# A language-model tower on one core: tiled products in the small attention, logits as extra columns, id rows broadcast by DMA, and the last normalisation of the rows on GpSimd

## Chip, core and metric

One core of a Trainium2 chip. The metric is the device time of one launch in microseconds (us). The engines are TensorE (PE, with its weight loads as PEld), VectorE (DVE), ScalarE (ACT), GpSimd (POOL) and SyncE (SP, which here issues the DMAs). Each runs its own list of instructions in order; they meet only at semaphores.

## What is computed

Token ids of 64 x 128 go through an embedding with grid positions, two attention blocks and two mixtures of experts, each applied to the normalised running row `h` and added to it. The part that matters most here is the last layer; it is cut to its core:

```python
x = layernorm(h)                                   # h: 64 x 128 x 128
y = layernorm(x, ln1_g, ln1_b)
q, k, v = ((y @ w + b).reshape(64, 128, 8, 16) for w, b in ((wq, bq), (wk, bk), (wv, bv)))
attn = softmax(einsum('bqhd,bkhd->bhqk', q, k) / 4.0, axis=-1)
ctx = einsum('bhqk,bkhd->bqhd', attn, v).reshape(64, 128, 128)
x = x + ctx @ wo + bo
moe_out = moe(layernorm(x, ln2_g, ln2_b), router_w, router_b, w1, b1, w2, b2)  # top 2 of 8, with a capacity
return h + x + moe_out
```

One tile of 128 rows is one sequence, with 8 heads of 16 columns. The two nested normalisations of a row of `h` are made from one mean and one variance: two scales per row give `x` and `y`.

## The kernel before

The tokens are 64 tiles (`nb`) of 128 rows and 128 columns, which stay in SBUF (`H`). Six phases follow each other, with a barrier of all engines between them (`finish`, `enter`): A, the first attention; B, the first mixture of experts; C, a state-space layer; D, the small attention; E, the routing of tokens to the 8 experts of the last layer; and then the experts on 71 sorted tiles. The work that the change touches is in the start, A, D and E.

**Start.** DVE works out three id rows per tile (token, row, column). SP writes them to DRAM (`ids_rows`) and reads them back into three partitions of `idrow` (L477), behind a long list of other loads; `fb2` and `b2` follow on the same queue.

**A** (`step(j, par)` on every engine, one tile per step). PE runs the scores (L1519), then `matmul(D[0:96, 128:256], spread, idrow[0:3, j+5])` (L1524), which copies the three id rows of tile j+5 to 32 partitions each. DVE compares that with a key column to get a one-hot tile (L1044), and PE multiplies it with the table (L1546). All this is five tiles ahead of the scores.

**D** (`attend(j, par)` on every engine, one tile per step, each engine working on several tiles in a step, in the order of its own code). Per tile:
- DVE: `stats` of the row of H (mean and variance, L1023 and L1025); POOL turns them into two scales (an addition, a power of -0.5 at L646, a product); DVE writes the normalised row `n2` (L1229) and the residual row into `named` (L1231); POOL adds a bias to `named` (L660).
- PE transposes `n2`, ACT copies it out (L1458), PE makes q, k, v (L1702 to L1704) in bank `A[1]`, ACT evacuates them (L1434 to L1436).
- DVE and POOL each mask k for four heads (`km`, L1243 and L653): the rows of the other heads are zero, so that one product of 128 rows by 512 columns gives the scores of four heads (L1710, two products into `C[0]` and `C[1]`). Each half waits for the exponentials of the same half of the tile before.
- DVE takes the maxima of four heads (L1221) and scales them (L1224); ACT takes exponentials per head (L1419). PE transposes the probabilities (L1739), ACT copies them out (L1427), and PE multiplies each head's with its values and a column of ones (L1731, 17 columns), so that the sums come with the context. DVE takes the reciprocal of the 8 sums (L1265) and scales the context (L1268).
- PE transposes the context, multiplies it with `ao` (L1716), DVE adds it to `named` (`x2`, L1257) and takes statistics; POOL adds `x2` to H (L664) and makes the scales; ACT writes the normalised row twice, into `n3` (L1442) and `named` (L1443); PE transposes `n3` and multiplies it with the router's weights (L1718), DVE adds the router's bias (L1250).

`run_steps` writes the first and last steps out and loops over the others, four to a pass. A wait in one engine's list holds everything behind it in that list. The order on DVE in a step is: `n2` and `named` of tile j+3, statistics of j+4, maxima of the first half, `km`, maxima of the second half, logits of j-7, `x2` of j-4 with statistics, context of j-2.

**E** (`routing`) works on whole tables of 64 x 8 values per partition on DVE, one instruction after another with a drain between.

Of the kernel before, what the change touches and what calls it, by code (L numbers as in the profile page):

```python
# [11 lines left out]
ALU = mybir.AluOpType  # L12
# [3 lines left out]
P = 128  # L16
# [33 lines left out]
def constants(nb):  # L50
# [16 lines left out]
        "head_of_row": (i[:, None] // DK == np.arange(HEADS)[None, :]) * 1.0,  # L67
# [7 lines left out]
    spread = np.zeros((P, TABLE_ROWS))  # L75
    for r in range(3):
        spread[r, 32 * r:32 * r + 32] = 1.0
    parts["spread"] = spread
# [40 lines left out]
def build(nc, io, out, nb, where):  # L119
# [7 lines left out]
    with ExitStack() as ctx:  # L127
# [62 lines left out]
        def room(*shape):  # L190
# [6 lines left out]
            if len(shape) == 3:  # L197
# [39 lines left out]
        zeroed, ids_ready, ids_placed = sem("zeroed"), sem("ids_ready"), sem("ids_placed")  # L237
        a_prep_pe, a_prep_dve = sem("a_prep_pe"), sem("a_prep_dve")

        bc_done, oh_ready, em_done, em_evac = (  # L240
            sem("bc_done"), sem("oh_ready"), sem("em_done"), sem("em_evac"))
# [30 lines left out]
        (d_mv1, d_rs1, d_n2, d_qkv, d_qv, d_km0, d_km1, d_pv, d_ctx, d_x2, d_lg, d_mv3, d_rs3, d_hadd, d_n3) = (  # L272
            sem(f"d_{n}") for n in ("mv1", "rs1", "n2", "qkv", "qv", "km0", "km1", "pv", "ctx", "x2", "lg", "mv3",
                                    "rs3", "hadd", "n3"))
# [3 lines left out]
        d_based = sem("d_based")  # L278
# [87 lines left out]
        aq, ak, av, ao = room(P), room(P), room(P), room(P)  # L366
        router_w, router_b = room(MOE_E), room(MOE_E)
# [3 lines left out]
        km, pts2 = room(HEADS, P), room(HEADS, P)  # L371
        prob2 = room(2, HEADS, P)
        vals = room(4, HEADS, DK + 1)
        turned = room(3, P)
        qT, n2, x2, n3 = room(2, P), room(2, P), room(2, P), room(2, P)
        kT, ctxs, bv_all, be2_all = (room(P) for _ in range(4))
        assert used[0] <= raw_end
        mva, mvc, va2, rs2x, mr2x = piece(2), piece(2), piece(2), piece(2), piece(2)
        rsc, mrc, vc, rctx = piece(1), piece(1), piece(1), piece(HEADS)
        sta, stc = piece(6), piece(6)  # L380

        used[0] = 512
# [40 lines left out]
        D_STEPS = dict(first=-4, last=nb + 6, loop_from=8, loop_to=nb - 5, unroll=4)  # L423
# [19 lines left out]
        def _(sp):  # L443
# [33 lines left out]
            sp.dma_start(idrow[0:3, :, :], ids_rows).then_inc(ids_placed, 16)  # L477
# [45 lines left out]
        def _(pool):  # L523
# [110 lines left out]
            pool.memset(vals[:, :, :, DK:DK + 1], 1.0)  # L634
            pool.drain()

            def attend(j, par):
                if on(j + 4):


# [317 lines left out]
        def _(dve):  # L958
# [258 lines left out]
            def attend(j, par):  # L1217
# [16 lines left out]
                if on(j + 4):  # L1234
                    wait(dve, d_rs1, j + 4, own=True)
                    stats(sta, mva, H[:, at(j + 4), :]).then_inc(d_mv1, 1)
# [582 lines left out]
```

## Time and profile before

| | us |
|---|---|
| median of 3 runs | 1976.01 |
| lowest, highest | 1974.94, 1979.14 |
| the profiled execution | 1976.2 |
| its span, first to last instruction | 1974.4 |

| engine | busy us | share of the span |
|---|---|---|
| PE | 1706.4 | 86% |
| DVE | 1340.9 | 68% |
| ACT | 1186.6 | 60% |
| POOL | 1025.4 | 52% |

The shares are means over phases with different limits, so they say little by themselves. The mean granted clock of TensorE was 0.931 of full speed. Phase A lasts from about 50 to 690 us of the span, B to about 1165, C to 1240, D to 1655, E to about 1700; the scatter of the rows and the experts fill the rest. A timeline row gives start, duration, engine, line, operation, the tile written and read, shapes and count; what stands in brackets is idle time of the engine just before and what ended it. A group row gives busy time and the mean of one instruction.

### The profile page before, as it was taken

Reading aid. Unit: us, or ns where it says so; the run is one execution under the profiler, and the core shown is the slowest. Engines: PE = TensorE matmul, PEld = TensorE weight load, DVE = VectorE, ACT = ScalarE, POOL = GpSimd, SP = SyncE. Lnnn points to the kernel's source line nnn. Section 1 sums busy time; section 2 is a strip of 40 time slices with the busy share of each in tenths; the row PEclk is TensorE's granted clock in tenths of the full one; section 3 lists DMA queues with packets and bytes.
Section 4 is the critical chain, followed back from the end, with each engine's and each line's share of the span. In section 5 each row is a group of like instructions: output and inputs, shape, how many; then the busy total and the mean of one; then the engine's idle time right before and its main releaser. Section 6 shows DMA issues by size and latency. Waiting matters only on the chain.

```text
span 1974.4 us, 43647 instructions
## 1 busy us (share of the span) xinstructions
PE 1706.4 (86%) x10679; PEld 1421.0 (72%) x10680; DVE 1340.9 (68%) x3793; ACT 1186.6 (60%) x3430; POOL 1025.4 (52%) x1789
## 2 busy tenths in 40 slices
PE   3999999999999949999999968799999994208887
PEld 2899999999999837777777746477778773207776
DVE  6777777777777686777777756688887775204443
ACT  0666666666666626777777742488888883104554
POOL 2455555555555324444444430477777772574555
PEclk7999999999999959999999979799999996558999
DMA  3000000000000090000000000000000003103330
GB/s 136 1 0 0 0 0 0 0 0 0 0 0 0 2 162 1 1 0 0 0 0 0 0 6 0 1 12 11 11 11 11 11 11 96 34 30 48 48 47 17
DMA packets 53554, 34.85 MB, mean 18 GB/s; under 512 B 10403, under 2 KB 49471, under 8 KB 53367
## 3 DMA queue, kind: packets, MB, share of 16 engines
q1 hardware_dynamic: 41226, 27.99, 6.2%
q0 software_dynamic: 12272, 6.22, 2.4%
q8 instruction: 22, 0.36, 0.1%
q14 instruction: 34, 0.28, 0.0%
HBM read 19.00 MB, written 17.86 MB: 19 GB/s over the span
## 4 chain that ended last, share of the span: by engine, by line
PE 48%; issue 12%; DVE 11%; POOLq 10%; DVEq 7%; POOL 5%; ACT 4%; DMA 1%; ACTq 1%; SPq 1%
PE bank L292 19%; PE bank L1532 6%; PE bank L1556 6%; PE bank L1519 6%; PE bank L1564 3%; ACT bank L1361 3%; DVE parts L1121 3%; POOL sorted_x L678 2%; POOLq L538 2%; POOLq L647 2%; DVEq L1284 2%; POOLq L668 1%; POOLq L645 1%; DVEq L1289 1%; PE bank L1524 1%
## 5 line engine op out<-in xcount | busy, mean ns | idle before, releaser
L292 PE MATMUL bank<-parts 128*128 128x512 f32 x2304 | 596.6, 404 | 15.6 <-DVE parts L1121 4.0
L292 PEld LDWEIGHTS bank<-parts 128*128 128x128 f32 x2304 | 416.4, 190 | 140.8 <-DVE parts L1121 61.1
L613 POOL TENSOR_TENSOR parts<-arena,parts 128x512 fp32r<-128x512 f32 x128 | 164.7, 1287 | 223.7 <-ACT parts L1354 223.7
L1361 ACT ACTIVATE bank<-bank,vecT 128x512 f32<-128x512 f32 x256 | 169.5, 662 | 109.0 <-PE bank L292 106.8
L1322 ACT ACTIVATE arena<-bank,small 128x128 f32<-128x128 f32 x512 | 179.8, 377 | 81.3 <-DVE small L1040 81.3
L1329 ACT ACTIVATE arena<-bank 128x512 f32<-128x512 f32 x128 | 76.5, 597 | 152.1 <-PE bank L292 147.2
L1419 ACT ACTIVATE arena<-bank,small 128x128 f32<-128x128 f32 x512 | 146.0, 368 | 26.1 <-issue 18.3
L690 POOL DMA_INDIRECT out<-arena x71 | 110.1, 1551 | 83.1 <-DVE arena L1300 79.7
L1132 DVE TENSOR_TENSOR bank<-bank,arena 128x512 f32<-128x512 f32 x128 | 89.3, 697 | 83.8 <-ACT bank L1361 83.7
L1485 ACT ACTIVATE arena<-bank,arena 128x128 f32<-128x128 f32 x284 | 81.0, 369 | 84.9 <-PE bank L1776 84.9
L1532 PE MATMUL bank<-arena 128*128 128x128 f32 x1024 | 130.8, 281 | 0.9 <-ACT arena L1315 0.9
L537 POOL TENSOR_SCALAR small<-small 128x1 f32<-128x1 f32 x192 | 43.0, 224 | 166.9 <-DVE small L1025 161.7
L539 POOL TENSOR_TENSOR small<-small,neg_half 128x1 f32<-128x1 f32 x192 | 112.8, 587 | 29.4 <-issue 17.2
L1710 PE MATMUL bank<-arena 128*128 128x512 f32 x256 | 125.1, 612 | 3.1 <-DVE arena L1243 2.3
L1556 PEld LDWEIGHTS bank<-arena 128*128 128x128 f32 x1024 | 124.2, 192 | 4.9
L1532 PEld LDWEIGHTS bank<-arena 128*128 128x128 f32 x1024 | 119.2, 192 | 9.5 <-issue 1.1
L1519 PE MATMUL bank<-arena 128*128 128x128 f32 x1024 | 124.8, 275 | 0.0
L1556 PE MATMUL bank<-arena 128*128 128x128 f32 x1024 | 124.6, 275 | 0.0
L1731 PEld LDWEIGHTS bank<-arena 128*128 128x128 f32 x1024 | 119.4, 192 | 1.6 <-issue 1.3
L1731 PE MATMUL bank<-arena 128*128 128x17 f32 x1024 | 119.0, 259 | 0.8 <-ACT arena L1427 0.8
L1519 PEld LDWEIGHTS bank<-arena 128*128 128x128 f32 x1024 | 119.4, 192 | 0.0
L1322 ACT ACTIVATION_READ_ACCUMULATOR arena<-bank,small 128x1 f32 x512 | 111.0, 217 | 0.0
(341 smaller groups left out, 3883.2 us busy)
## 6 DMA issues: line engine op xcount, KB each, us to landing
sorted_x<-empty SPq DMA_DIRECT2D x1, 4579.5 KB, 39.0
arena<-sorted_x SPq DMA_DIRECT2D x71, 64.5 KB, 1.8
out<-big SPq DMA_DIRECT2D x16, 256.0 KB, 2.3
big<-in_L_ffn_w SPq DMA_DIRECT2D x1, 2048.0 KB, 9.3
con<-in_constants SPq DMA_DIRECT2D x1, 1731.5 KB, 8.8
out<-arena POOLq DMA_INDIRECT x71
sorted_x<-wide,arena POOLq DMA_INDIRECT x64, 2.3
arena<-in_L_ffn_W SPq DMA_DIRECT2D x1, 1023.0 KB
```

The lines of the kernel that those rows point to most:

```text
L292: last = eng.matmul(dst, lhs[a], rhs[b], start=start and k == 0, stop=stop and k == 2)
L539: return pool.tensor_tensor(out, ve, neg_half[:], ALU.pow)
L613: pool.tensor_tensor(hid_lo[:, c % 4], hid[:, (c // 2) % 2], hid_hi[:, c % 4].bitcast(F32), ALU.subtract).then_inc(lo_even, 1)
L690: pool.indirect_dma_start(out.rearrange("b t d -> (b t) d"), bass.IndirectOffsetOnAxis(ap=tile_token[:, n:n + 1], axis=0), tile_y[:, n, :] ...
L1322: last = act.activation(prob[:, c, :], C[h][:, k * P:k * P + P], ACT.Exp, bias=negm[:, c:c + 1], scale=SCALE, accum_out=rsum[:, c:c + 1])
L1361: act.activation(ring[c % 4][:], ring[c % 4][:], ACT.Gelu, bias=fb1[:, c:c + 1]).then_inc(gelu_done, 1)
L1419: last = act.activation(prob2[:, par % 2, c, :], C[h][:, k * P:k * P + P], ACT.Exp, bias=negm[:, c:c + 1], scale=DK ** -0.5)
L1519: last = pe.matmul(C[h][:, k * P:k * P + P], wq[:, c, :], gws[:, c, :], start=True, stop=True)
L1532: last = pe.matmul(E[:, 0:P], pts[:, c, :], us[:, (par + 1) % 2, c, :], start=c == 0, stop=c == HEADS - 1)
L1556: last = pe.matmul(A[h][:, k * P:k * P + P], wv[:, c, :], xws[:, c, :], start=True, stop=True)
L1710: pe.matmul(C[h][:], qT[:, par % 2], half(km, h), start=True, stop=True).then_inc(d_s, 1)
L1731: last = pe.matmul(D[:, h * (DK + 1):(h + 1) * (DK + 1)], pts2[:, h, :], vals[:, (par - 2) % 4, h, :], start=True, stop=True)
```

## The change

- Start and A: SP reads each id row back 32 times, into 96 partitions, in six DMAs: three for the first 8 tiles (`ids_placed`), three for the others (`ids_rest`). The product with `spread` (L1524) goes; DVE's one-hot instruction reads `idrow` in SBUF.
- D, scores: q and k are cut into two halves of 64 rows (4 heads). Four products of 64 rows by 256 columns take the place of two of 128 by 512; products of the two halves alternate, and each half writes its own bank. They wait for both halves of the exponentials. One `km` instruction on DVE, which reads k in PSUM, masks for all heads; POOL's and ACT's parts in this go.
- D, context: `vals` holds each head's 16 columns beside 16 zeros; eight products with 32 columns each write 32 partitions of the transposed context. The sums now come from the exponentials (`accum_out`). DVE takes reciprocals of them, each written 16 times to make 128 columns (`rinv2`), PE transposes that, ACT copies it out, and DVE multiplies the context with it while it evacuates (`ctxT`).
- D, normalisation: the scales come for four tiles at once, with statistics taken seven tiles ahead; POOL makes the residual row from `n2` with `ratio`, adds the bias, and at the end normalises the rows (`shifted`), which ACT did.
- Logits: `router_w` is appended to `av` and to `ao` as 8 columns, and the two parts are put together in E by seven instructions on whole tables. The preparation of D computes the constants for it.

The core of the diff:

```diff
+            for first, last, placed in ((0, 8, ids_placed), (8, nb, ids_rest)):
+                for k in range(3):
+                    sp.dma_start(idrow[32 * k:32 * k + 32, first:last, :],
+                                 ids_rows[k, first:last, :].partition_broadcast(32)).then_inc(placed, 16)
...
 POOL, attend:
+                if par == 0 and on(j + 4):
+                    wait(pool, d_n2, j + 4, own=True)
+                    wait(pool, d_mv1, j + 8, own=True)
+                    pool.tensor_scalar(va2[:, :, 0], mva[:, :, 1], LN_EPS, None, ALU.add)
+                    pool.tensor_scalar(va2[:, :, 1], mva[:, :, 1], 1 + LN_EPS, LN_EPS ** 2, ALU.mult, ALU.add)
+                    pool.drain()
+                    pool.tensor_tensor(rs2x, va2, neg_half[:].unsqueeze(2).broadcast_to([P, 4, 2]), ALU.pow)
+                    pool.drain()
+                    pool.tensor_tensor(mr2x, rs2x[:, :, 1], mva[:, :, 0], ALU.mult)
+                    pool.tensor_tensor(s12, rs2x[:, :, 0], rs2x[:, :, 1], ALU.mult)
+                    pool.drain().then_inc(d_rs1, 4)
+                    pool.tensor_tensor(ratio[:, b], s12, va2[:, :, 1], ALU.mult)
+                    pool.drain()
                 if on(j + 2):
+                    wait(pool, d_n2, j + 3, own=True)
+                    pool.tensor_tensor(scaled[:, par % 2], n2[:, par % 2], ratio[:, at(j + 2)].broadcast_to([P, P]), ALU.mult)
                     pool.drain()
+                    pool.tensor_tensor(named[:, at(j + 2), 0:P], scaled[:, par % 2].unsqueeze(1), ctx_bias.unsqueeze(1), ALU.add).then_inc(d_based, 1)
+                if on(j - 3):
+                    wait(pool, d_x2, j - 2, own=True)
+                    pool.tensor_tensor(rows, rows, named[:, at(j - 3), 0:P], ALU.add).then_inc(d_hadd, 1)
+                if par == 2 and on(j - 3):
+                    wait(pool, d_mv3, j - 2, own=True)
...
+                if on(j - 6):
+                    pool.tensor_tensor(shifted.unsqueeze(1), row, rsc[:, k:k + 1].unsqueeze(2).broadcast_to([P, 1, P]), ALU.mult)
+                    pool.drain()
+                    pool.tensor_tensor(row, shifted.unsqueeze(1), mrp[:, k:k + 1].unsqueeze(2).broadcast_to([P, 1, P]), ALU.subtract)
...
 DVE, attend:
+                if on(j - 1):
+                    wait(dve, d_exp, 2 * j)
+                    wait(dve, d_t3, j + 2)
+                    dve.reciprocal(rinv2[:, (par + 1) % 2].rearrange("p (h n) -> p h n", n=DK),
+                                   rsum2[:, (par + 1) % 2].unsqueeze(2).broadcast_to([P, HEADS, DK])).then_inc(d_rinv, 1)
                 if on(j + 3):
+                    wait(dve, d_rs1, j + 7 - k)
                     wait(dve, d_t3, j + 2)
+                    wait(dve, d_based, j + 2)
+                    dve.tensor_scalar(n2[:, (par + 1) % 2].unsqueeze(1), H[:, at(j + 3), :], rs2x[:, k, 1:2], mr2x[:, k:k + 1],
+                                      ALU.mult, ALU.subtract).then_inc(d_n2, 1)
+                if on(j + 1):
+                    wait(dve, d_s, 2 * j)
+                    wait(dve, d_qkv, j + 2)
+                    dve.scalar_tensor_tensor(km[:, (par + 1) % 2], A[1][:, P:2 * P].unsqueeze(1).broadcast_to([P, 4, P]), bk_col,
+                                             const("head_in_half").unsqueeze(2).broadcast_to([P, 4, P]), ALU.add, ALU.mult)
+                    dve.tensor_copy(direct[:, at(j + 1), :], A[1][:, 3 * P:3 * P + MOE_E].unsqueeze(1))
+                    dve.drain().then_inc(d_km, 1)
                 if on(j):
                     largest(0)
                     largest(1)
...
+                if on(j + 7):
+                    stats(sta[:, k], mva[:, k], H[:, at(j + 7), :]).then_inc(d_mv1, 1)
...
+                    dve.tensor_tensor(ctxT[:, par % 2], D[:, 0:P], turned[:, 1, :], ALU.mult).then_inc(d_ctx, 1)
...
 ACT, attend:
                         last = act.activation(prob2[:, par % 2, c, :], C[h][:, k * P:k * P + P], ACT.Exp, bias=negm[:, c:c + 1],
+                                              scale=DK ** -0.5, accum_out=rsum2[:, par % 2, c:c + 1])
...
 PE, attend:
                 if on(j):
                     wait(pe, d_qv, j + 1)
+                    wait(pe, d_exp, 2 * j)
+                    for k in range(2):
+                        for h in range(2):
+                            m = slice(64 * h, 64 * h + 64)
+                            last = pe.matmul(C[h][:, 256 * k:256 * k + 256], qT[m, par % 2],
+                                             km[m, par % 2, 2 * k:2 * k + 2, :].rearrange("p h k -> p (h k)"), start=True, stop=True)
...
+                    for o in range(2):
+                        for t in range(4):
+                            last = pe.matmul(D[32 * t:32 * t + 32, 0:P], vals[:, (par - 2) % 4, 2 * t + o, :], pts2[:, 2 * t + o, :],
+                                             start=o == 0, stop=o == 1)
```

## Rows read from the trace of the kernel before

**Rows 1.** Windows of two stages: us, busy (instructions) per engine, clock

```profile
core 0: us, PE busy (x) PEld busy (x) DVE busy (x) ACT busy (x) POOL busy (x), PEclk, DMA share, GB/s
100.00:650.00 550.00, 550.00 (x4069) 508.46 (x4068) 434.22 (x1320) 344.73 (x1210) 280.91 (x715) 1.00 0.00 0
1340.00:1640.00 300.00, 294.51 (x2034) 237.86 (x2032) 236.25 (x733) 258.33 (x795) 230.32 (x482) 0.99 0.04 11
```

**Rows 2.** Timeline of PE, two steps of stage A: start, us, line, shape

```profile
632.22 1.95 PE L1519 MATMUL bank<-arena 128*128 128x128 f32 x16
634.10 0.45 PE L1524 MATMUL bank<-wide,con 3*96 x2
...
642.23 1.95 PE L1519 MATMUL bank<-arena 128*128 128x128 f32 x16
...
651.67 1.95 PE L1519 MATMUL bank<-arena 128*128 128x128 f32 x16
```

**Rows 3.** Timeline of SP and of PE at the start

```profile
27.79 0.24 SPq L477 DMA_DIRECT2D wide<-ids_rows  x1
...
33.51 0.71 PE L1524 MATMUL bank<-wide,con 3*96 3x128 f32 x2 [5.24 <-DMA wide<-ids_rows]
```

**Rows 4.** Timeline of PE: first, middle and last score product of stage D

```profile
1255.27 1.19 PE L1710 MATMUL bank<-arena 128*128 128x512 f32 x1 [2.30 <-DVE arena L1243]
...
1404.30 1.88 PE L1710 MATMUL bank<-arena 128*128 128x512 f32 x4
...
1633.62 0.60 PE L1710 MATMUL bank<-arena 128*128 128x512 f32 x1
```

**Rows 5.** Timeline of ACT: exponentials of stage A, then of D

```profile
404.12 0.37 ACT L1322 ACTIVATE arena<-bank,small 128x128 f32<-128x128 f32 x1 [1.31 <-DVE small L1040]
...
406.78 0.24 ACT L1322 ACTIVATION_READ_ACCUMULATOR arena<-bank,small 128x1 f32 x1
...
1499.66 1.14 ACT L1419 ACTIVATE arena<-bank,small 128x128 f32<-128x128 f32 x4 [0.29 <-DVE small L1224]
1500.68 0.51 ACT L1458 ACTIVATE arena<-bank 128x384 f32<-128x384 f32 x1
```

**Rows 6.** DVE groups by shape over the span: busy us, mean ns

```profile
L1072 DVE RECIPROCAL small<-small 128x4 f32<-128x4 f32 x128 | 21.7, 169 | 0.0
...
L780 DVE RECIPROCAL arena<-arena 128x64 f32<-128x64 f32 x1 | 0.6, 553 | 0.1
```

**Rows 7.** Timeline of DVE in stage D, most of a step

```profile
1508.59 0.34 DVE L1229 TENSOR_SCALAR arena<-big,small 128x128 f32 x1
...
1509.96 0.69 DVE L1221 TENSOR_REDUCE small<-bank 128x4 f32<-128x512 f32 x1
1510.80 0.17 DVE L1224 TENSOR_SCALAR small<-small 128x4 f32<-128x4 f32 x1
1510.91 0.69 DVE L1243 TENSOR_TENSOR arena<-arena,con 128x512 f32<-128x512 f32 x1
...
1512.73 0.29 DVE L1257 TENSOR_TENSOR arena<-bank,wide 128x128 f32<-128x128 f32 x1
1513.18 0.29 DVE L1023 BATCH_NORM_STATS2 small<-arena 128x6 f32<-128x128 f32 x1 [0.16 <-issue]
1513.55 0.18 DVE L1025 BATCH_NORM_AGGREGATE small<-small 128x2 f32<-128x6 f32 x1
```

**Rows 8.** Timeline of DVE in stage A: the factor before an exponential

```profile
403.92 0.17 DVE L1040 TENSOR_SCALAR small<-small 128x4 f32<-128x4 f32 x1
```

**Rows 9.** POOL groups by shape over the span: busy us, mean ns

```profile
L646 POOL TENSOR_TENSOR small<-small,neg_half 128x2 f32<-128x2 f32 x64 | 48.0, 750 | 10.3 <-issue 8.7
...
L664 POOL TENSOR_TENSOR big<-big,arena 128x128 f32 x52 | 23.6, 455 | 0.1
...
L644 POOL TENSOR_SCALAR small<-small 128x1 f32<-128x1 f32 x64 | 14.1, 220 | 4.0
...
L626 POOL TENSOR_TENSOR rstd<-rstd,neg_half 128x64 f32<-128x64 f32 x1 | 10.6, 10565 | 0.1
```

**Rows 10.** A DVE group of the routing stage: busy us, mean ns

```profile
L789 DVE TENSOR_TENSOR arena<-arena 128x512 f32<-128x512 f32 x2 | 1.4, 692 | 0.2
```

More of the change, by code:

```diff
@@ L421, in build @@
         ffn_b1 = io["L0_ffn_b1"].rearrange("e f -> (e f)")
[L423 removed]
+        D_STEPS = dict(first=-7, last=nb + 5, loop_from=8, loop_to=nb - 9, unroll=4)
         def run_tiles(eng, step):
@@ L771, in over_experts, with over_rows @@
                 return t.unsqueeze(2).broadcast_to([P, nb, MOE_E])
+            def over_rows(t):
+                return t.unsqueeze(1).broadcast_to([P, nb, MOE_E])
+            dve.tensor_tensor(direct, direct, over_experts(ratio), ALU.mult)
+            dve.tensor_tensor(cmp, over_experts(mrstd[:]), over_rows(router_sum), ALU.mult)
+            dve.tensor_tensor(logits, logits, over_rows(router_ctx), ALU.add)
+            dve.drain()
+            dve.tensor_tensor(cmp, cmp, over_rows(router_b), ALU.subtract)
+            dve.tensor_tensor(logits, logits, direct, ALU.add)
+            dve.drain()
+            dve.tensor_tensor(logits, logits, over_experts(rstd[:]), ALU.mult)
+            dve.drain()
+            dve.tensor_tensor(logits, logits, cmp, ALU.subtract)
+            dve.drain()
             dve.tensor_reduce(best, logits, X, ALU.max)
@@ new lines, in attend @@
+                if on(j - 3):
+                    k = (par + 1) % 4
+                    wait(dve, d_wl, j - 2)
+                    wait(dve, d_based, j - 2)
+                    row = named[:, at(j - 3), 0:P]
+                    dve.tensor_tensor(row, row, E[:, 0:P].unsqueeze(1), ALU.add)
+                    dve.tensor_copy(logits[:, at(j - 3), :], E[:, P:P + MOE_E].unsqueeze(1))
+                    dve.drain().then_inc(d_x2, 1)
+                    wait(dve, d_rs3, j - 3 - k, own=True)
+                    stats(stc[:, k], mvc[:, k], named[:, at(j - 3), 0:P]).then_inc(d_mv3, 1)
@@ L1438, in attend @@
                     act.drain().then_inc(d_qv, 1)
-                if on(j - 5):
-                    wait(act, d_t3, upto(j + 2, nb + 8), own=True)
-                    wait(act, d_rs3, j - 4, own=True)
-                    act.activation(n3[:, (par + 1) % 2], x2[:, (par - 1) % 2], ACT.Identity, bias=mrc, scale=rsc)
-                    act.activation(named[:, at(j - 5), 0:P], x2[:, (par - 1) % 2].unsqueeze(1), ACT.Identity, bias=mrc, scale=rsc)
-                    act.drain().then_inc(d_n3, 1)
@@ new lines, in attend @@
+                if on(j - 3):
+                    wait(pe, d_ctx, j - 2)
+                    wait(pe, d_x2, j - 3)
+                    pe.matmul(E[:, 0:P + MOE_E], ctxT[:, (par + 1) % 2], ao_router, start=True, stop=True).then_inc(d_wl, 1)
+                if on(j + 2) or on(j - 2):
+                    wait(pe, d_ts, j + 2)
+                    if on(j + 2):
+                        wait(pe, d_n2, j + 3)
+                        last = pe.transpose(A[0][:, 0:P], n2[:, par % 2], ident)
+                    if on(j - 2):
+                        wait(pe, d_rinv, j - 1)
+                        last = pe.transpose(A[0][:, P:2 * P], rinv2[:, par % 2], ident)
```

216 lines of the change are left out of this document (81 added, 135 removed).

## The prediction

> **What bounds the kernel now.** I read the stages first, then the engine rows inside the two stages that the change touches. From 100 to 650 us (the first attention, one tile per step) PE has no idle time at all, and from 1340 to 1640 us (the small attention) it is busy 294.5 of 300 us [rows 1]. The first reading is firm: in stage A time goes as PE's work goes. The second is weaker, since ACT, DVE and POOL are also at 258, 236 and 230 of 300 us there: four engines are nearly full, so a step that gets shorter on one of them shows nothing until the others and the order of waits between them allow it. From the first score product at 1255.27 to the last at 1633.62 there are 63 steps [rows 4]: 378.4/63 = 6.01 us each. So the question for stage D is what one step costs afterwards, from the order that the waits make.
>
> **Stage A: the broadcast product goes.** A step with L1524 runs from 632.22 to 642.23, 10.01 us; the next, in which only that product has dropped out (its tile ids are used up), from 642.23 to 651.67, 9.44 us [rows 2]. So the two passes of L1524 cost 0.57 us. They stand in 58 steps in which PE is full: 58 x 0.57 = -33.1 us. The one-hot instruction stays on DVE and reads SBUF instead of PSUM; cover for it is DVE's waiting in stage A (434 of 550 us busy, 2.1 us free per step of 10 [rows 1]), so nothing is charged. If that cover were gone it would cost about its 0.3 us per step, 17 us.
>
> 0.57 us is more than two passes need (the same 128-wide f32 products take 1.95 us for 16 passes, 0.24 for two [rows 2]); L1524's shape is 3*96 where its neighbours have 128*128, so about 0.33 us goes with the two changes of shape. The new code puts four of them (to 64 rows and back, to 32 columns and back) into each step of stage D: by this row 4 x 0.17 = 0.7 us of PE per step there. [...]
>
> **Start.** PE sits idle 5.24 us until the id rows land at 33.5, after an issue at 27.8 [rows 3]. Now three small broadcasts (128 KB each) land before the first one-hot, over 96 partitions instead of 3, and no product stands between. They pass fb2's and b2's loads on SP's queue, which are needed only in later stages; the three large ones behind them (3 x 32 partitions x 28 KB) are needed from tile 8 on, at step 3, after the prologue. If they land 3.5 us after the first issue (I take this, less than the 5.7 us of the narrower load), the first one-hot starts near 31, where the first product started at 33.5: -3 us. Bounds: -4 (landing at 30) and +3 (the broadcasts take longer than the present 5.7 us).
>
> **Stage D: the chain of one step.** The products now wait for *both* halves of the exponentials of the tile before (d_exp 2j), and DVE's first instruction of a step, the new reciprocal, waits for the same. Behind it on DVE are queued n2, the masked keys, the copy of the direct logits, and only then the two maxima on which ACT's exponentials wait. That is one serial loop from exponential end (E) to exponential end:
> - release 0.1 (an exponential starts 0.03 after the end of the factor it waits for [rows 5, 8]);
> - reciprocal of 128 columns (8 sums, each written 16 times): not in the trace. 128x4 takes 169 ns, 128x64 takes 553 ns [rows 6]. From these, 0.17 + 124 x 6.4 ns = 0.97, say 0.99 us with the slope of the upper part. Ends: 0.29, what other 128-wide DVE instructions take [rows 7], and 1.11, twice the 128x64. I take 0.99, as only rows 6 have the operation;
> - n2 0.30 (0.34 long, overlapping its neighbour [rows 7]); masked keys, now all heads in one instruction of 128x512, 0.65 (0.69 long [rows 7]); copy of 8 columns and drain 0.25. The first maximum starts at E + 2.29;
> - maximum to factor 0.84 [rows 7]; factor to exponential 0.20 [rows 5, 8]. Exponentials start at E + 3.33. ACT's evacuations of q and v (three copies now) wait for the masked keys; at an estimated 0.25 each, as the exponentials without sums [rows 5], and a drain, they end at about E + 3.25, just covered;
> - eight exponentials with a sum each: 404.12 to 407.02 in stage A, 2.90 us [rows 5]. Without sums four took 1.02, so the sums cost 0.9 us per step; the copy of the turned tiles between the halves 0.35 (0.51 at 384 columns with a drain [rows 5]; now 256 without).
>
> Sum 6.58 us per step. [...]
>
> What the tiling gains does not enter. The score products before take 1.88 us [rows 4]; as they were, plus a switch and two releases (0.17 + 0.2), they would be with DVE at E + 2.25; run side by side (five slots for eight passes, as the two passes of one product follow each other) at E + 1.6. DVE comes to the maximum at E + 2.29 either way. PE's work per step, 5.9 us at most [rows 1], plus 0.7 of switches, less some 0.3 for a transpose and the logits product that go, stays below the step too. [...]
>
> **Stage D: the wait on POOL.** Normalisation factors now come for four tiles at once. In a step J divisible by four POOL waits for DVE's statistics of tile J+7, late in that step: maxima to E + 2.29 + 2 x 0.95 = 4.19, addition, logits and drain 0.55, two statistics of 0.55 each [rows 7]: 5.84. Then two small instructions (0.22 each), a power over 8 columns, two more, drains of 0.16. The power: 128x2 takes 750 ns, 128x64 10565 [rows 9], so 158 ns a column and 1.70 us for 8. That is 5.94 + 3.06 = 9.00. Behind it on POOL: ratio, the scaled row and the row with bias (0.46 each), ending at 10.45. DVE's n2 of step J+1 waits for the factors *and* for that row (d_based j+2), so it starts at 10.55; without a wait it would at 6.58 + 0.1 + 0.99 = 7.67. Stall 2.88 us, once in four steps, in front of keys, maxima and exponentials, for the 15 batches from step 0 to 56. The last normalisation, now on POOL's rows and not on ACT, adds 1.2 us to each POOL step and a batch of 2.6 at J+2; POOL's sum is then about 4.5 of a step, so it is charged nothing. Its cover is the wait for the next statistics.
>
> Stage D: 63 x 6.58 + 15 x 2.88 = 414.5 + 43.2 = 457.7 us against 378.4: +79.3.
>
> **Around it.** Two more exchanges between PE and DVE in the preparation of D, 1.0 to 2.0 us each, and before the first tile three more statistics and the longer power, about 2.5: I take +5 (2 to 8). The tail loses the transposed last normalisation and gains four row pairs on POOL: 0, within 3. Routing gets seven whole-table instructions on DVE, in series with everything: 7 x 0.72 (0.69 long [rows 10]) = +5.0.
>
> Sum: -33.1 - 3 + 79.3 + 5 + 5 = +53.2. The profiled execution took 1976.2 us (span 1974.4), the median is 1976.0: forecast 2029 us.
>
> **The rivals.**
> - *Faster: the loads set D, not the order.* If waits overlapped better than I read, the fullest engine would set the step: DVE with 4.7 us busy now (236 of 300 us [rows 1]) plus the reciprocal, 5.7. Then D is 63 x 5.7 = 359, -19, and the time 1976 - 19 - 33 - 3 + 10 = 1931. The deciding point is a mean step of 6.4 us in D. For it: four balanced engines already run at nearly their sums. Against: the order of DVE behind d_exp is plain in the code.
> - *The batch comes in time.* No stall, the chain stays: 2029 - 43 = 1986. For it, POOL has waits to spare; against, DVE's statistics stand late in the step.
> - *Reciprocal as cheap as a copy* (0.29): chain 5.88, stall 3.58, D 424, time 1996. Rows 6 speak against.
> [...]
> - *The tiles don't run side by side*, so the change doesn't do what its name says: PE keeps its 1.88, time 2029 to 2035, inside the forecast.
>
> **How the numbers follow.** Forecast with or without side-by-side tiles 0.65 (its own range 2012 to 2046); slow clock 0.10; no stall 0.07; cheap reciprocal 0.06; faster 0.12. About 0.2% is what a measurement of this kernel can tell from no change. Slower takes all but the faster rival and a part of the no-stall case: faster 0.13, same 0.04, slower 0.83. The range leaves out the faster rival and the far end of the slow clock: 1984 to 2065.
>
> **What would show it.** Stage A steps of 9.44 us without a 3*96 product; the reciprocal near 1 us, first on DVE after the exponentials; in D three short steps and a long one, with DVE idle before n2 on POOL; ACT idle before the first exponential on DVE's factor. Wrong would be: D at 6.4 us a step or less, n2 never waiting on POOL, or the maximum waiting for PE rather than for DVE's own queue.

## The result, and the profile after

The changed kernel takes 2024.4 us (median; 2023.4 to 2029.2) against 1976.9 us before (1974.9 to 1979.1) on the same chip: 1.0245 times as long, with a 95% interval of 1.0224 to 1.0265. The forecast was 2029 us, slower, in a range of 1984 to 2065. The profiled execution has a span of 2021.6 us, 47.2 more than before.

First the stages: windows of the changed kernel, with busy time (and instructions) of each engine, then the granted clock of TensorE as a share of full speed.

```profile
core 0: us, PE busy (x) PEld busy (x) DVE busy (x) ACT busy (x) POOL busy (x), PEclk, DMA share, GB/s
100.00:600.00 500.00, 500.00 (x3816) 473.49 (x3815) 415.31 (x1272) 332.55 (x1166) 269.04 (x689) 1.00 0.00 0
1300.00:1640.00 340.00, 231.94 (x1954) 168.00 (x1953) 235.54 (x689) 218.55 (x1012) 144.73 (x355) 0.86 0.03 9
```

Stage A is full of PE work as before. In stage D no engine is full any more: PE went from 98% [rows 1] to 68% of the time, and DVE, ACT and POOL stand at 69, 64 and 43%. Where every engine has some third of its time free or more, the order of the waits is to be looked at before the work of any one engine.

Now PE's timeline of the changed kernel: two score groups of stage A, one step apart, and the first and the last score group of stage D.

```profile
594.42 1.95 PE L1545 MATMUL bank<-arena 128*128 128x128 f32 x16
...
603.86 1.95 PE L1545 MATMUL bank<-arena 128*128 128x128 f32 x16
...
1219.57 2.08 PE L1739 MATMUL bank<-arena 64*128 64x256 f32 x8
...
1677.46 2.08 PE L1739 MATMUL bank<-arena 64*128 64x256 f32 x8 [2.60 <-ACT arena L1459]
```

A step of stage A lasts 9.44 us, where it lasted 10.01 [rows 2]. Stage D lasts 457.9 us over its 63 steps, where it lasted 378.4 [rows 4].

The difference of the two spans, taken apart at rows that both traces have (first score group, last context group of A, first product of D's preparation, first and last score group of D, start of the routing). In the changed kernel the routing begins with the new L794, and L805 is the maximum with which it began before:

| part | forecast, us | measured, us |
|---|---|---|
| start, to the first score group | -3 | 52.23 to 48.16: -4.1 |
| stage A, its steps | -33.1 | -34.3 |
| between stage A and D's preparation | 0 | -0.1 |
| preparation and ramp of D | +5 | +2.8 |
| stage D, 63 steps | +79.3 | +79.5 |
| tail of D | 0 | -2.7 |
| seven instructions in the routing | +5.0 | +4.9 |
| behind them | 0 | +1.2 |
| sum | +53.2 | +47.2 |

Stage D repeats a pattern of four steps. Here is DVE of the changed kernel from the second step behind a stall to the next stall: the reciprocal (L1270), n2 (L1277), keys (L1282), logits (L1284), maxima and factors (L1262, L1265), statistics (L1057).

```profile
1446.66 0.95 DVE L1270 RECIPROCAL arena<-small 128x128 f32<-128x128 f32 x1 [0.39 <-ACT arena L1459]
1447.53 0.25 DVE L1277 TENSOR_SCALAR arena<-big,small 128x128 f32 x1
1447.70 0.75 DVE L1282 SCALAR_TENSOR_TENSOR arena<-bank,vecT,con 128x512 f32<-128x512 f32 x1
1448.36 0.16 DVE L1284 COPY arena<-bank 128x8 f32 x1
1448.71 0.69 DVE L1262 TENSOR_REDUCE small<-bank 128x4 f32<-128x512 f32 x1 [0.20 <-issue]
1449.55 0.17 DVE L1265 TENSOR_SCALAR small<-small 128x4 f32<-128x4 f32 x1
...
1453.05 0.95 DVE L1270 RECIPROCAL arena<-small 128x128 f32<-128x128 f32 x1 [0.48 <-ACT arena L1459]
...
1458.68 0.18 DVE L1057 BATCH_NORM_AGGREGATE small<-small 128x2 f32<-128x6 f32 x1
...
1459.35 0.95 DVE L1270 RECIPROCAL arena<-small 128x128 f32<-128x128 f32 x1 [0.18 <-ACT arena L1459]
1464.02 0.34 DVE L1277 TENSOR_SCALAR arena<-big,small 128x128 f32 x1 [3.72 <-POOL wide L664]
```

The reciprocals stand 6.39 and 6.30 us apart, the next interval is 10.32 us, the one after it 6.66. Over the whole stage twelve of the intervals are 10.3 us and three at its ends 8.1, 9.0 and 9.2: the 15 stalls of the forecast. In the first of the three the profile puts n2's wait down to PE (L1751) and not to POOL. The reciprocal takes 0.95 us and waits for ACT's last exponential (L1459); in the stalled step n2 waits 3.72 us for POOL's row with bias (L664). The same stall on POOL:

```profile
1459.03 0.23 POOL L650 TENSOR_SCALAR small<-small 128x4 f32<-128x4 f32 x1 [6.14 <-DVE small L1057]
...
1459.68 1.66 POOL L653 TENSOR_TENSOR small<-small,neg_half 128x8 f32<-128x8 f32 x1 [0.16 <-issue]
...
1461.64 0.20 POOL L656 TENSOR_TENSOR small<-small 128x4 f32<-128x4 f32 x1
1462.11 0.20 POOL L658 TENSOR_TENSOR arena<-small 128x4 f32 x1 [0.26 <-issue]
1462.68 0.40 POOL L662 TENSOR_TENSOR arena<-arena 128x128 f32<-128x128 f32 x1 [0.37 <-issue]
1463.32 0.45 POOL L664 TENSOR_TENSOR wide<-arena,rowsP 128x128 f32 x1 [0.25 <-issue]
```

POOL has been idle for 6.14 us when DVE's statistics of the fourth tile come (L1057), and only then starts the batch: it is late because it waits, not because it is busy. PE in the same steps:

```profile
1446.68 1.13 PE L1739 MATMUL bank<-arena 64*128 64x256 f32 x8 [0.27 <-ACT arena L1459]
1447.75 0.50 PE L1746 MATMUL bank<-arena 128*128 128x136 f32 x2
...
1448.39 0.64 PE L1761 MATMUL bank<-arena 128*32 128x128 f32 x16
1448.97 1.09 PE L1769 MATMUL bank<-con,arena 128*128 128x128 f32 x8
...
1468.38 0.77 PE L1730 MATMUL bank<-arena 128*128 128x128 f32 x2 [5.63 <-ACT arena L1486]
...
1469.96 2.08 PE L1739 MATMUL bank<-arena 64*128 64x256 f32 x8
```

The group behind the tiled scores begins 1.07 us after they do (1447.75), the one behind the tiled context 0.58 us (1448.97). Behind the stall, in which PE sat idle for 5.63 us, the same eight passes take 2.08 us. Windows over the score groups of both steps show why, in the column PEclk:

```profile
1468.40:1472.00 3.60, 3.60 (x15) 2.53 (x15) 2.57 (x8) 2.55 (x12) 1.62 (x4) 0.50 0.00 0
1446.60:1448.90 2.30, 2.22 (x28) 1.54 (x28) 2.04 (x5) 1.25 (x4) 1.45 (x6) 1.00 0.37 113
```

PE is granted 0.50 of full speed in the window behind the stall and 1.00 in the other. In the step behind a stall DVE does wait for the scores; here the step behind the previous stall:

```profile
1442.41 0.69 DVE L1262 TENSOR_REDUCE small<-bank 128x4 f32<-128x512 f32 x1 [0.56 <-PE bank L1739]
```

A lower clock is found elsewhere too, and costs nothing there: between 1291 and 1618 us six of the 33 score groups that follow no stall take 1.35 to 2.08 us, at a granted clock of 0.79 to 0.50, and their steps are as long as the others. One of them starts at 1393.65, just ahead of the reciprocal (1393.72). Behind the stall the products for q, k and v are slow first (0.77 us for L1730, 0.49 or less in the other steps), and the scores start 0.30 us after the reciprocal (1469.96 and 1469.66).

### The profile page after: what moved, and what is told of

Same layout as the page of the kernel before. It is cut to its first block, busy times and chain, and to the rows that moved or that the text cites. A ratio compares the mean times of both kernels' runs of the same rounds, so it can differ in the third digit from the quotient of the medians.

```text
span 2021.6 us, 43075 instructions
## 1 busy us (share of the span) xinstructions
PE 1612.2 (80%) x10623; PEld 1330.8 (66%) x10624; DVE 1356.8 (67%) x3805; ACT 1157.7 (57%) x3810; POOL 922.9 (46%) x1645
## 4 chain that ended last, share of the span: by engine, by line
PE 48%; DVE 15%; issue 11%; ACT 9%; DVEq 8%; POOLq 4%; POOL 3%; SPq 1%; DMA 1%; ACTq 0%
PE bank L287 18%; PE bank L1553 6%; PE bank L1577 6%; PE bank L1545 6%; ACT arena L1459 5%; PE bank L1585 3%; DVE small L1262 3%; ACT bank L1399 3%; DVE parts L1153 3%; POOL sorted_x L696 2%; PE bank L1739 2%; DVEq L1322 2%; DVE arena L1282 1%; POOLq L654 1%; DVEq L1285 1%
## 5 line engine op out<-in xcount | busy, mean ns | idle before, releaser
L1360 ACT ACTIVATE arena<-bank,small 128x128 f32<-128x128 f32 x512 | 180.3, 378 | 81.1 <-DVE small L1072 81.1
L1459 ACT ACTIVATE arena<-bank,small 128x128 f32<-128x128 f32 x512 | 182.7, 382 | 41.8 <-DVE small L1265 41.8
L1730 PE MATMUL bank<-arena 128*128 128x128 f32 x128 | 34.9, 360 | 124.4 <-ACT arena L1486 124.1
L1577 PEld LDWEIGHTS bank<-arena 128*128 128x128 f32 x1024 | 124.1, 191 | 4.9
L1553 PE MATMUL bank<-arena 128*128 128x128 f32 x1024 | 124.9, 275 | 0.9 <-ACT arena L1353 0.9
L1545 PE MATMUL bank<-arena 128*128 128x128 f32 x1024 | 124.8, 275 | 0.0
L1577 PE MATMUL bank<-arena 128*128 128x128 f32 x1024 | 124.5, 275 | 0.0
L1553 PEld LDWEIGHTS bank<-arena 128*128 128x128 f32 x1024 | 119.5, 192 | 1.1 <-issue 1.1
L1545 PEld LDWEIGHTS bank<-arena 128*128 128x128 f32 x1024 | 119.4, 192 | 0.0
L1459 ACT ACTIVATION_READ_ACCUMULATOR arena<-bank,small 128x1 f32 x512 | 113.1, 221 | 0.0
L1730 PEld LDWEIGHTS bank<-arena 128*128 128x128 f32 x128 | 22.7, 222 | 137.2 <-issue 112.8
L1739 PE MATMUL bank<-arena 64*128 64x256 f32 x512 | 95.0, 501 | 21.7 <-ACT arena L1459 21.6
L1360 ACT ACTIVATION_READ_ACCUMULATOR arena<-bank,small 128x1 f32 x512 | 110.9, 217 | 0.0
L1069 DVE TENSOR_REDUCE small<-bank 128x4 f32<-128x512 f32 x128 | 88.5, 691 | 30.4 <-PE bank L1545 30.4
```

Of the source, the lines that this page charges most:

```text
L1069: dve.tensor_reduce(mx[:, m], heads4(C[h]), X, ALU.max)
L1360: last = act.activation(prob[:, c, :], C[h][:, k * P:k * P + P], ACT.Exp, bias=negm[:, c:c + 1], scale=SCALE, accum_out=rsum[:, c:c + 1])
L1459: last = act.activation(prob2[:, par % 2, c, :], C[h][:, k * P:k * P + P], ACT.Exp, bias=negm[:, c:c + 1], scale=DK ** -0.5, accum_out=rsu ...
L1545: last = pe.matmul(C[h][:, k * P:k * P + P], wq[:, c, :], gws[:, c, :], start=True, stop=True)
L1553: last = pe.matmul(E[:, 0:P], pts[:, c, :], us[:, (par + 1) % 2, c, :], start=c == 0, stop=c == HEADS - 1)
L1577: last = pe.matmul(A[h][:, k * P:k * P + P], wv[:, c, :], xws[:, c, :], start=True, stop=True)
```

## The experiments

Two theories were to be tried for the 79.5 us of stage D: that the batch of factors costs its 15 stalls, and that DVE's queue behind the exponentials costs the rest. Beside them stood the gain of stage A, and whether the tiling, the first thing that the change names, enters at all. In the table each run is compared with runs of the kernel before on the same chip; the last column is its median less the 2024.4 us of the changed kernel. Beside these runs the kernel before had medians of 1974.9 to 1977.7 us, so a last column of some 3 us is no difference.

| run | us | against before (95% interval) | against the changed kernel, us |
|---|---|---|---|
| e7, rows alone | 1938.1 | 0.9802 (0.9785 to 0.9818) | -86.2 |
| e1, statistics early | 1962.7 | 0.9921 (0.9904 to 0.9938) | -61.7 |
| e5, rows first | 1989.5 | 1.0078 (1.0060 to 1.0096) | -34.9 |
| e2, reciprocal late | 2021.1 | 1.0225 (1.0204 to 1.0246) | -3.3 |
| e3, e1 and e2 | 1944.9 | 0.9825 (0.9808 to 0.9843) | -79.5 |
| e4, other order of tiles | 2020.0 | 1.0233 (1.0215 to 1.0252) | -4.3 |
| e10, scores twice | 2040.6 | 1.0332 (1.0315 to 1.0350) | +16.2 |
| e11, context three times | 2023.3 | 1.0245 (1.0226 to 1.0264) | -1.1 |
| e8, reciprocal of 8 columns | 1919.6 | 0.9715 (0.9698 to 0.9733) | -104.8 |
| e9, e8 with split scores | 1906.5 | 0.9655 (0.9638 to 0.9672) | -117.9 |
| e12, e8 with scores twice | 1963.1 | 0.9935 (0.9918 to 0.9951) | -61.3 |

**The gain of stage A by itself.** The kernel before, with only this part of the change:

```diff
+            for first, last, placed in ((0, 8, ids_placed), (8, nb, ids_rest)):
+                for k in range(3):
+                    sp.dma_start(idrow[32 * k:32 * k + 32, first:last, :], ...
-                    pe.matmul(D[0:TABLE_ROWS, P:2 * P], const("spread", 3), idrow[0:3, at(j + 5), :],
-                              start=True, stop=True).then_inc(bc_done, 1)
...
+                    dve.tensor_scalar(onehot[0:TABLE_ROWS, (par + 1) % 2, :].unsqueeze(1), idrow[0:TABLE_ROWS, at(j + 5), :],
```

> The kernel before with the id rows by DMA and without the spread product, stage D as it was. Theory (the gain of stage A is a sum of its own): steps of 9.44 us instead of 10.01 in 58 steps and a start 4 us earlier, 37 us less than before, 1939 us. Rival (stage A and what follows are held by something else, so the gain comes back as waiting later on): less than 15 us.

It took 1938.1 us against 1977.7, 39.6 us less, as the sum of start and steps says. The gain isn't given back: stage D stays as full as it was.

```profile
1300.00:1590.00 290.00, 285.33 (x1967) 230.43 (x1966) 230.37 (x712) 249.26 (x768) 226.23 (x475) 0.99 0.04 11
```

So the change holds a part that is worth 39 us, and its parts in stage D and routing cost 86.

**The stall: give the batch time.** DVE takes the statistics one tile earlier:

```diff
-                if on(j + 7):
-                    k = (par + 3) % 4
-                    wait(dve, d_rs1, j + 7 - k, own=True)
-                    stats(sta[:, k], mva[:, k], H[:, at(j + 7), :]).then_inc(d_mv1, 1)
+                if on(j + 8):
+                    k = par % 4
+                    wait(dve, d_rs1, j + 8 - k, own=True)
+                    stats(sta[:, k], mva[:, k], H[:, at(j + 8), :]).then_inc(d_mv1, 1)
```

> Theory (the stall is the wait for the batch of factors): in the changed kernel one step of four lasts 10.32 us and the one behind it 6.66 where the others last 6.30 to 6.39; DVE waits in it before n2 for POOL's row behind the batch. With the statistics taken one tile earlier the batch can run while DVE still has a step to do, so n2 no longer waits for POOL and every step lasts about 6.3 us: 15 x (4.0 + 0.36) = 65 us less, 1959 us. Rival (POOL's batch of 3 us costs POOL's own time, wherever it stands): the long step only moves, under 20 us less, above 2004 us.

61.7 us less. DVE's rows at a batch, where the stall was, and POOL's start of it:

```profile
1454.52 0.95 DVE L1270 RECIPROCAL arena<-small 128x128 f32<-128x128 f32 x1
1455.39 0.25 DVE L1277 TENSOR_SCALAR arena<-big,small 128x128 f32 x1
...
1460.91 0.95 DVE L1270 RECIPROCAL arena<-small 128x128 f32<-128x128 f32 x1 [0.40 <-ACT arena L1459]
```

```profile
1449.66 0.23 POOL L650 TENSOR_SCALAR small<-small 128x4 f32<-128x4 f32 x1 [1.59 <-DVE arena L1277]
```

POOL now begins on DVE's n2 (L1277), at the start of a step, and n2 follows the reciprocal by 0.87 us in every step. All intervals but some at both ends of the stage are 6.3 to 6.5 us, and the mean of all is 6.31. The batch itself, unchanged and on the same engine, costs nothing once it doesn't wait. The step behind the stall falls from 6.66 to 6.3 as well, and the clock of stage D rises: 0.95 between 1300 and 1500 us, against 0.86 in the changed kernel.

**The stall by a part.** POOL's scaled row and row with bias go ahead of the batch, the statistics stay late:

```diff
             def attend(j, par):
+                if on(j + 2):
+                    wait(pool, d_n2, j + 3, own=True)
+                    ... the scaled row, the row with bias, as they were
                 if par == 0 and on(j + 4):
                     ... the batch
-                if on(j + 2): ...
```

> The changed kernel with POOL's scaled row and row with bias put ahead of the batch of factors instead of behind it. Theory (n2 waits for the end of POOL's queue): n2 is held then by the factors alone, which are done some 1.8 us before the row behind them (1461.9 against 1463.77 in the trace of the changed kernel); long steps lose 1.4 to 1.8 us, 15 of them 21 to 27, 1997 to 2003 us. Rival (the statistics' lateness alone sets n2, or POOL's rows cost the same wherever they stand): under 8 us.

34.9 us less, more than expected. DVE at a batch:

```profile
1414.37 0.95 DVE L1270 RECIPROCAL arena<-small 128x128 f32<-128x128 f32 x1 [0.18 <-ACT arena L1459]
1417.06 0.35 DVE L1277 TENSOR_SCALAR arena<-big,small 128x128 f32 x1 [1.73 <-POOLq L662]
```

The long steps are 8.30 us instead of 10.32. The wait fell from 3.72 to 1.73 us, by 2.0 and not by the 1.4 to 1.8 expected: the rows behind L656 above show why. Between the end of the factors and L664 stand not only two rows of 0.40 and 0.45 us but the ratio (L658) and gaps of 0.26, 0.37 and 0.25 us, where the code has drains. The next step is 6.40 us instead of 6.66 in nine of the twelve full patterns. Stage D, from the first score group to the last, takes 426.2 us instead of 457.9, 31.7 less; the other 3 us lie outside it.

**The chain: take the reciprocal off it.** It goes behind the two maxima; the next user of its result is a step later:

```diff
-                if on(j - 1):
-                    ... the reciprocal, first in the step
                 if on(j + 3):
...
                     largest(1)
+                if on(j - 1):
+                    ... the reciprocal, as it was
```

> Theory (the step is the chain from the exponentials' end over DVE's queue): with the reciprocal of 0.95 us behind the two maxima instead of ahead of n2 and the keys, the short steps lose up to 0.95 us each, 6.3 to about 5.4, until DVE's own sum (243 us busy in some 48 steps, 5.06 us) or ACT's sets them; long steps lose some 0.7. In all 30 to 60 us less, 1965 to 1995 us. Rival (the exponentials wait for something else that ends at the same time, q and v on ACT or the scores on PE): under 12 us less.

3.3 us less, which is no more than the spread of these runs (2017.5 to 2025.2): the theory missed by an order of magnitude, and the run went as its rival says, though not for the rival's reason. DVE at a batch and a step later:

```profile
1402.49 0.34 DVE L1272 TENSOR_SCALAR arena<-big,small 128x128 f32 x1 [4.85 <-POOL wide L664]
...
1405.65 0.95 DVE L1287 RECIPROCAL arena<-small 128x128 f32<-128x128 f32 x1
...
1412.34 0.95 DVE L1287 RECIPROCAL arena<-small 128x128 f32<-128x128 f32 x1
```

n2 waits 4.85 us where it waited 3.72. In the changed kernel one of four reciprocals lies in the stall, where it costs nothing; moved, it delays the statistics for which POOL waits. The four steps of a pattern last 10.88 + 6.69 + 5.95 + 6.30 = 29.82 us, against 10.32 + 6.66 + 6.39 + 6.30 = 29.67.

**Both.**

> Theory (two separate costs, stall and chain): the sum of both edits, 95 to 125 us less than the changed kernel, 1900 to 1930 us, every step of stage D near 5.4 us. Rival (both edits take away the same waiting): no more than the larger of the two, about 65 us less, 1959 us.

79.5 us less, between theory and rival: with the stall gone the move is worth 17.8 us more than e1, not the 30 to 60 expected. Two reciprocals of DVE, one step apart:

```profile
1401.53 0.95 DVE L1287 RECIPROCAL arena<-small 128x128 f32<-128x128 f32 x1
...
1407.46 0.95 DVE L1287 RECIPROCAL arena<-small 128x128 f32<-128x128 f32 x1
```

5.93 us, and in this step DVE waits for no other engine: its only gaps are two of 0.2 us that the profile puts down to issue, and shorter ones of 0.05 to 0.14 us. That is DVE's own length, in the order of its queue; the forecast's rival had put DVE's busy sum at 5.7. The chain of 6.30 us lay only 0.37 us above it, so 0.37 is all that shortening the chain can give while the work stays on DVE. Two of four steps reach it. The other two last 6.30 and 6.16 us, and the mean of the stage is 6.01; in the longer one n2 comes late, and the profile names no engine for that:

```profile
1416.63 0.35 DVE L1272 TENSOR_SCALAR arena<-big,small 128x128 f32 x1 [0.49 <-issue]
```

What holds it is not shown.

**Take the work off DVE.** The statistics early, POOL's rows first, and the reciprocal on 8 columns; POOL spreads it over 128:

```diff
+                    dve.reciprocal(rsmall[:, (par + 1) % 2], rsum2[:, (par + 1) % 2]).then_inc(d_r8, 1)
...
+                    pool.tensor_tensor(rinv2[:, (par + 1) % 2].rearrange("p (h n) -> p h n", n=DK),
+                                       rsmall[:, (par + 1) % 2].unsqueeze(2).broadcast_to([P, HEADS, DK]),
+                                       const("ones").rearrange("p (h n) -> p h n", n=DK), ALU.mult).then_inc(d_rinv, 1)
```

> Statistics one tile earlier, POOL's rows ahead of the batch, and the reciprocal on 8 columns behind the maxima, spread to 128 columns by POOL. Theory (with the stall gone and the reciprocal off the chain, DVE's own work of 5.93 us per step is the bound): 0.75 us less work on DVE lets the step fall to the chain of scores, maxima and exponentials, about 5.5 us; 25 us less than with both edits of before, 1920 us. Rival (another engine is at the same bound, POOL with its batches or ACT): within 8 us of 1945, or above it.

1919.6 us, as the theory says: 25.3 less than with both edits. It differs from that run in POOL's order too, and the share of this isn't separated. The mean step is 5.62 us, and DVE's maximum now waits for PE's scores, most in this step:

```profile
1419.12 0.69 DVE L1270 TENSOR_REDUCE small<-bank 128x4 f32<-128x512 f32 x1 [0.43 <-PE bank L1746]
```

In the three steps before it the gap is 0.30, 0.19 and 0.19 us; some 0.2 stands there in the changed kernel as well, behind DVE's drain. The clock of stage D is 1.00 between 1300 and 1500 us.

**Split the wait for the exponentials.** As e8, with the scores of a half behind that half's exponentials:

```diff
-                    wait(pe, d_exp, 2 * j)
-                    for k in range(2):
-                        for h in range(2):
+                    for h in range(2):
+                        wait(pe, d_exp, 2 * j + h - 1)
+                        for k in range(2):
```

> As the run with the reciprocal of 8 columns, and the score products of a half wait for that half's exponentials alone, halves one after another (so not side by side). Theory (with DVE lighter, the wait for both halves is what the chain costs): the first half's scores are ready before the second half's exponentials end, and the step falls to DVE's or ACT's sum, 5.0 to 5.2 us: 15 to 25 us less than that run. Rival (side-by-side scores are worth more than the earlier start): no less, or up to 40 us more.

1906.5 us, 13.1 less (somewhat under the 15 to 25 expected), and the fastest of all: 68 us less than the kernel before (1974.9). Its windows:

```profile
1300.00:1500.00 200.00, 170.16 (x1521) 129.15 (x1521) 164.00 (x547) 172.09 (x803) 127.94 (x317) 1.00 0.04 12
```

The step is 5.43 us in the mean, 5.27 to 5.76 away from the ends of the stage, with DVE busy 82% and ACT 86%; it doesn't reach 5.2. What holds it there was not tried further. From the first score group to the last stage D takes 342.1 us now, 36 less than before the change: with its waits put in order the change gains in this stage too.

**Does the tiling enter?** First the order of the tiled products was changed, the two of one row group next to each other, and the two of one column group (h outside k, t outside o).

> The changed kernel with the products of one row group, and of one column group, put next to each other, so that tiles follow instead of running side by side. Theory (the step is DVE's queue behind the exponentials; PE is ready first): the scores end later, at most as late as DVE's keys and copy, so no change within 6 us of 2024. Rival (the side-by-side tiles carry the step, and the change would be worse without them): scores 0.65 us and context 1.1 us longer on the path, 30 to 100 us more.

The time agrees with the theory, but the run doesn't test it. PE's scores in it:

```profile
1451.33 1.14 PE L1739 MATMUL bank<-arena 64*128 64x256 f32 x8 [0.45 <-ACT arena L1459]
```

1.14 us, as in the changed kernel, and the context takes 0.67 us for 0.64: tiles run side by side in this order too. So instead PE's work was made longer, with the same values computed again.

```diff
-                    for k in range(2):
+                    for n, k in enumerate((0, 1, 0, 1)):
                         for h in range(2):
```

> The changed kernel with every score product computed twice (the same values), 0.85 us more on PE per step: 1.07 us become about 1.92, near the 1.72 of the untiled products plus a switch. Theory (DVE reaches the maximum about 2.1 us after the exponentials' end, whatever PE does): no change in the steps at full clock, at most 0.15 us in each; in the step behind the stall, where PE is at half clock and DVE waits for it already, up to 1.7 us: 2024 to 2050 us, lower if the added work keeps the clock up. Rival (the scores are on the path): 0.85 us in each of 63 steps, 2078 us or above.

```profile
1447.13 3.18 PE L1739 MATMUL bank<-arena 64*128 64x256 f32 x16
...
1454.61 2.00 PE L1739 MATMUL bank<-arena 64*128 64x256 f32 x16 [0.39 <-ACT arena L1459]
```

```profile
1450.34 0.69 DVE L1262 TENSOR_REDUCE small<-bank 128x4 f32<-128x512 f32 x1 [1.66 <-PE bank L1739]
...
1456.63 0.69 DVE L1262 TENSOR_REDUCE small<-bank 128x4 f32<-128x512 f32 x1 [0.20 <-PE bank L1739]
```

Scores of 2.00 us move nothing in three of four steps: the intervals are 10.30, 6.38 and 6.29 us, and the gap ahead of DVE's maximum is 0.20 us as in the changed kernel. Only the step behind the stall grows, from 6.66 to 7.75 us in most of the patterns: its scores take 3.18 us (PEclk is 0.50 in the first half of them) and DVE waits 1.66. This happens behind fourteen stalls, and these fourteen steps last 16.2 us longer together, which is the whole difference. The context by itself:

```diff
-                    for o in range(2):
+                    for o in (0, 1, 0, 1, 0, 1):
                         for t in range(4):
```

> The changed kernel with the context products computed three times (the same values): 0.58 us become about 1.74, the time of the untiled ones (1.71). Theory (PE sits idle 1.5 us per step before the next q, k and v products, so the added 1.16 us disappear in that): within 10 us of 2024. Rival (the context's own gain is on the path): 1.16 us in each of 63 steps, 2097 us.

```profile
1449.02 1.52 PE L1761 MATMUL bank<-arena 128*32 128x128 f32 x48
...
1451.97 0.49 PE L1730 MATMUL bank<-arena 128*128 128x128 f32 x2 [0.40 <-ACT arena L1486]
```

No change, -1.1 us: the context takes 1.52 us for 0.64, and what is added comes out of PE's wait for the turned tile (0.40 us left of 1.52 in the changed kernel). And where DVE's queue is shorter:

> The run with the reciprocal of 8 columns, with every score product computed twice, 0.85 us more on PE. Theory (without the reciprocal DVE is at the maximum before the scores are, and waits for PE there, so only now does the length of the scores enter): 0.6 to 0.85 us in each of 63 steps, 38 to 54 us more, 1957 to 1973 us. Rival (PE is off the path here too): within 10 us of 1920.

```profile
1406.06 0.69 DVE L1270 TENSOR_REDUCE small<-bank 128x4 f32<-128x512 f32 x1 [1.08 <-PE bank L1746]
```

The same edit costs 43.5 us, 0.69 in the mean of 63 steps, and DVE waits 1.1 us for PE. So tiled scores are worth their time only once the work ahead of the maximum is off DVE; in the changed kernel as it stands their gain lies off the path.

## Why the prediction was right

The sign, the size and the mechanism held; the forecast came out 4.6 us above the median, its sum 6 us above the difference of the spans.

- *Stage A and start.* -33.1 and -3 forecast, -34.3 and -4.1 measured; the first one-hot starts at 31.18, as said (31). e7 shows that this gain stands by itself.
- *The chain of a short step.* 6.58 us forecast, 6.30 to 6.39 measured. From its rows (1446.66 to 1453.05): reciprocal 0.87 to the next start for 0.99, n2 0.17 for 0.30, keys 0.66 for 0.65, logits and drain 0.35 for 0.25, maximum to factor 0.84, factor to exponential 0.20, exponentials, copy and release 3.30 for 3.35. I had charged n2 its length less an overlap of 0.04; its neighbour starts 0.17 behind it. The reciprocal itself took 0.95 us, near the 0.97 from the rows.
- *The stall.* 2.88 us forecast; n2 comes 4.67 us behind the reciprocal instead of 0.87, so 3.80. POOL's batch starts 0.14 later than I had it, its queue is 4.74 long for 4.51 and its release 0.25 for 0.10: that is 0.5. The other 0.4 is the error of the short step (0.28) and of the reciprocal (0.12) with its sign turned: POOL's answer comes at a time of its own, so what n2 would have gained in the step is waited for in the stall. So the errors cancel in part, and four steps are 29.67 us against 29.2 forecast. The rest cancels by luck: the 44 steps from 1291.68 to 1618.00 took 326.3 us, 5.1 more than forecast, and the 19 at the two ends of the stage, with shorter stalls and steps down to 5.87 us, took 4.9 less. The +79.5 is right to 0.2 us by more luck than its terms deserve.
- *That both are causes.* e1 and e5 show the stall as a cause, with its dose: the wait cut by 2.0 us gives 35 us, cut wholly 62. What remains in e1 is 6.31 us a step against 6.01 before. That this is the chain is shown by e3 and e8, in which the step shrinks as work is taken out of it (6.01 and 5.62 us); e3 shows that DVE's own queue of 5.93 us lies so close under the chain that moving work along it could not give much. The forecast treated a loaded DVE as far away (5.7 against 6.58); that step was weak, though it didn't enter the sum.
- *The tiling doesn't enter.* Held: e10 and e11, for the steps at full clock. That tiles don't run side by side, a rival, is refuted: the scores take 1.13 us where the same number of columns took 1.88 [rows 4], and the context 0.64 where sixteen passes of 128 columns take 1.95 in stage A. My five slots for eight passes were the wrong picture of the right number: sixteen passes end after 1.92 us (e10), eight after 1.07, so eight more cost 0.85, and 0.22 stands once. The 0.7 us that I charged PE for changes of shape is tested by no run.
- *The slow clock*, to which the forecast gave 0.10, was there in one step of four: PE is granted 0.50 behind the 5.6 us in which it waits, and DVE waits 0.56 us for it. That step is 6.66 us instead of 6.3; 15 x 0.36, some 5 us of the 79.5, is an estimate of its price. It is no state of the whole stage: in the step from 1446.66 PE is granted 1.00.
- *Preparation and tail.* +2.8 for +5 and -2.7 for 0. I had sized the ramp too high; which of its parts, the runs don't tell apart. Behind the last score group the routing starts after 19.3 us instead of 22.0. I take it that the turned normalisation had cost more of the tail than the four row pairs on POOL that came in its place; no run shows it. The seven instructions of the routing took 4.87 us for 5.0. No run undoes the logits or POOL's last normalisation by themselves, so what else they give or cost stays open.

## What to carry to other kernels

A batch that gathers four tiles' statistics saves an engine's time (here one power of 1.66 us on POOL where four took 0.75 each [rows 9]) but sets a date: look at when its last input is made and when its first output is wanted, and give it a whole step between them; here one tile of lead was worth 62 us and cost nothing. Before work is moved along a chain, add up the queue of the engine that it stays on: where that sum is just below the step, only work that leaves the engine counts. A part that ends early gains nothing until the wait that ends last has gone, so test a part by making it longer.

## What the runs showed of the hardware

- By their times PE runs tiles of different row or column groups side by side in both orders of issue that were tried: 1.14 us with a row group's passes next to each other (e4), 1.13 alternating (the changed kernel), against 1.88 for the same columns untiled [rows 4]; 0.67 and 0.64 for column groups. With a wait between the two halves of the scores it is 1.58 us for both (e9).
- The reciprocal's time goes with the columns that it writes, equal or not: 0.17 us for 4, 0.20 for 8 (e8), 0.55 for 64 different ones [rows 6], 0.95 for 128 of which each 16 are equal. Spreading 8 results was cheaper as a product on POOL (0.20 and 0.40 us in e8), which had time to spare (125.6 of 200 us busy).
- After 5.63 us without work PE ran its next group of eight score passes at a granted clock of 0.50, in 2.08 us instead of 1.13. With the long idle time gone the clock of the stage rose from 0.86 to 0.95 (e1), and to 1.00 at steps of 5.6 us (e8). A long wait isn't needed: in e1 a group (1454.54) took 2.08 us at 0.50 behind waits of 1.69 and 0.39 us.
- The gaps in POOL's batch of the changed kernel, where the code has drains, are 0.15 to 0.37 us; a multiplication over 4 columns itself takes 0.20.
